# Emitting the FFN drain before the 2:4 mask, splitting the gate projection in two column halves, and issuing two small loads from SP: an eight-core attention and FFN layer

## The chip, the cores and the metric

The kernel runs on all 8 NeuronCores of one Trainium2 chip. Each core takes half of the sequence of one of the four batch entries: 2048 rows of width 2048. The metric is device time in microseconds (us) of the slowest core, from the start to the end of one execution. The engines are called PE (TensorE, matmuls), DVE (VectorE), ACT (ScalarE), POOL (GpSimd) and SP (SyncE, which here only issues DMAs).

## The reference

```python
def _L0_attn_ref(x, Wq, Wv, Wg, Wo, beta, ln_g, ln_b):
    q = (x @ Wq).reshape(B, S, H, Dh)
    v = (x @ Wv).reshape(B, S, H, Dh)
    lam = sigmoid(beta)
    states[s] = lam * states[s - 1] + v[s]
    y = layernorm(q * states) * ln_g + ln_b
    return (y * silu(x @ Wg)) @ Wo

def _L0_ffn_ref(x, w_gate, w_up, w_down):
    h = silu(x @ w_gate) * (x @ w_up)
    # of each 4 neighbours in h, the 2 of largest magnitude stay
    return sparsify_2to4(h) @ w_down

x = x + _layernorm(_L0_attn_ref(_layernorm(x), ...))
x = x + _layernorm(_L0_ffn_ref(_layernorm(x), ...))
```

x is (4, 4096, 2048) in float32, the four attention weights are 2048x2048, w_gate and w_up are 2048x8192, w_down is 8192x2048. (The listing is shortened: the scan is written as its recurrence, the mask as a comment.)

## The kernel before

A core treats its 2048 rows as 16 tiles of 128 rows. A program object `P` takes operations in the order in which the Python code emits them; `P.op(engine, f, reads, writes)` appends to that engine's own list and adds the semaphore waits that the named resources ask for. Each engine then runs its list strictly in that order. So the place of a call in the Python code sets the order of the work on each engine, and a call that is moved changes the order only on the engines on which it stands beside others' work.

The stages, in order:

- Setup, then `load_square_weight` for Wq and Wv: SP loads halves of 128x1024 through four staging buffers, and DVE and ACT cast them in turn to bf16 (L613 and L617).
- `lnab_bcast` (L362 to L380): ln_g and ln_b, one row each, are loaded by DMAs that POOL issues (L363, L375) into the same row of fpool[0]; PE broadcasts each to 128 partitions in psA (L368), and DVE copies it (L373, L379) into stg[0], a staging buffer of the weights. The second load waits for the first broadcast.
- `carry_prologue` (xprev loads, L385), `attn_qv_scan`, then `attn_gate`. In `attn_gate`, for each tile t: 16 transposes (L336) with copies on ACT (L341), the projection of 64 matmuls of 128x512 into psB (L356), the drain of tile t-1 (16 transposes, DVE copies L346, a store by POOL), the load of the next tile of x by SP (L516) and its normalization on DVE (L519), one Silu of 128x2048 on ACT (L536), and the product with the stored attention rows on DVE (L540).
- `attn_out`: the projection with Wo, LayerNorm and residual.
- `ffn`: the 8192 inner columns are cut into 8 chunks of 1024 (`ic`). For each chunk and each tile t, PE does 32 matmuls for gate into psA's lower half (L731), then 32 for up into its upper half (L744); ACT takes the Silu (L736), DVE multiplies it with up into one of three h buffers (L754, "the product"), ACT takes the magnitudes (L759, "Abs"), and DVE works out the 2:4 mask with eight small operations and applies it (L769 to L792, "the mask"). The h buffers are t_mat, l3_mat (l_mat in the rows) and fpool[2] (fp in the rows).
- `drain` handles a tile some iterations later: 8 transposes of h into psA's lower half (L675), two copies of 128x512 to bf16 on ACT (L682), 32 matmuls with w_down into psB (L692, "down"), a DVE copy of psB to a staging buffer (L701), and a POOL DMA that adds it to s_acc in HBM. Drained is tile t-2 (in the last chunk t-1). In the last chunk `drain` also calls `emit_ln4`: reload of the sum from s_acc and of the residual, LayerNorm on DVE and ACT (L310, L313, L315, L318, L652, L656), and the store of the output by SP.
- At the last tile of a chunk, `load_q` loads the next chunk's gate and up weights during the up matmuls of tile 15; the two or one tiles still pending are drained at the start of the next chunk, before `load_fdc` loads w_down. The loads of s_xn3T, from which gate and up work, stand on SP behind all of these.

The call of `drain` in the tile loop stands behind the mask:

```python
P.op("vector", ...)   # L754 the product
P.op("scalar", ...)   # L759 Abs
...                   # L769 to L792 the mask
maxp = 2 if ic < NIC - 1 else 1
if len(pending) >= maxp:
    drain(pending.pop(0))
pending.append((t, ic))
```

Of the kernel before, what the change touches and what calls it, by code (L numbers as in the profile page):

```python
# [19 lines left out]
NIC = I // ICW  # L20
# [121 lines left out]
def build():  # L142
# [205 lines left out]
                    psA[:, half * 1024:(half + 1) * 1024]),  # L348
                    reads=[r_A[half]], writes=[dst_res, r_A[half]])

    def proj_mms(xT_ap, xT_res, w_sb, w_res, psum, psum_res):
        for kc in range(KC):
            def f(t, xT_ap=xT_ap, w_sb=w_sb, psum=psum, kc=kc):
                ins = None
                for n in range(4):
                    ins = t.matmul(psum[:, n * 512:(n + 1) * 512], xT_ap[:, kc, :],  # L356
                                   w_sb[:, kc, n * 512:(n + 1) * 512],
                                   start=(kc == 0), stop=(kc == KC - 1))
                return ins
            P.op("tensor", f, reads=[xT_res, w_res[kc]], writes=psum_res)  # L360

    def lnab_bcast():  # L362
        P.op("gpsimd", lambda g: g.dma_start(out=fpool[0][0:1, :], in_=lng_d[:, :]), dma=True,  # L363
             writes=[r_fp[0]])
        def bc_mm(tt, srcrow):
            ins = None
            for n in range(4):
                ins = tt.matmul(psA[:, n * 512:(n + 1) * 512], ones_row[:],  # L368
                                srcrow[:, n * 512:(n + 1) * 512], start=True, stop=True)
            return ins  # L370
        P.op("tensor", lambda t: bc_mm(t, fpool[0][0:1, :]),
             reads=[r_fp[0], r_const], writes=[r_A[0], r_A[1]])
        P.op("vector", lambda v: v.tensor_copy(lng_bc, psA[:]),  # L373
             reads=[r_A[0], r_A[1]], writes=[r_stg[0], r_A[0], r_A[1]])
        P.op("gpsimd", lambda g: g.dma_start(out=fpool[0][0:1, :], in_=lnb_d[:, :]), dma=True,  # L375
             reads=[r_fp[0]], writes=[r_fp[0]])
        P.op("tensor", lambda t: bc_mm(t, fpool[0][0:1, :]),
             reads=[r_fp[0], r_const], writes=[r_A[0], r_A[1]])
        P.op("vector", lambda v: v.tensor_copy(lnb_bc, psA[:]),  # L379
             reads=[r_A[0], r_A[1]], writes=[r_stg[0], r_A[0], r_A[1], r_fp[0]])  # L380
# [124 lines left out]
    def attn_gate():  # L505
        load_square_weight(wg_d, wslotA, r_wA)

        def drain_ygT(t):
            transpose_tile(fpool[t % 2][:], r_fp[t % 2], bpool[3], r_bp[3],
                           evac_eng="vector")  # L510
            P.op("gpsimd", lambda g, t=t: g.dma_start(out=s_ygT[t], in_=bpool[3][:]),
                 dma=True, reads=[r_bp[3]], writes=[r_sygT[t]])

        def prep(t):
            fx = t % 2
            P.op("sync", lambda s, t=t, fx=fx: s.dma_start(  # L516
                out=fpool[fx][:], in_=x_d[t * 128:(t + 1) * 128, :]), dma=True,
                writes=[r_fp[fx]])
            P.op("vector", lambda v, fx=fx, t=t: v.tensor_scalar(  # L519
                fpool[2][:], fpool[fx][:], ln1m[:, t:t + 1], ln1r[:, t:t + 1],  # L520
                ALU.subtract, ALU.mult),
                reads=[r_fp[fx], r_ln1], writes=[r_fp[2]])

        prep(0)
        pend = None
        for t in range(NT):
            fx = t % 2
            bx = t % 2
            transpose_tile(fpool[2][:], r_fp[2], bpool[bx], r_bp[bx])
            xT = bpool[bx][:].rearrange("p (a b) -> p a b", b=128)  # L530
            proj_mms(xT, r_bp[bx], wslotA, r_wA, psB, [r_B[0], r_B[1]])
            if pend is not None:
                drain_ygT(pend)
            if t + 1 < NT:
                prep(t + 1)
            P.op("scalar", lambda s, fx=fx: s.activation(fpool[fx][:], psB[:], AF.Silu),  # L536
                 reads=[r_B[0], r_B[1]], writes=[r_fp[fx], r_B[0], r_B[1]])
            P.op("gpsimd", lambda g, t=t: g.dma_start(out=bpool[2][:], in_=s_yaff[t]),
                 dma=True, reads=[r_syaff[t]], writes=[r_bp[2]])
            P.op("vector", lambda v, fx=fx: v.tensor_tensor(fpool[fx][:], bpool[2][:],  # L540
                                                            fpool[fx][:], ALU.mult),
                 reads=[r_bp[2]], writes=[r_fp[fx], r_bp[2]])
            pend = t
        drain_ygT(pend)
# [93 lines left out]
    def ffn():  # L638
# [76 lines left out]
        for ic in range(NIC):  # L715
# [3 lines left out]
            for t in range(NT):  # L719
# [19 lines left out]
                for q in range(4):  # L739
# [9 lines left out]
                    if t == NT - 1 and ic + 1 < NIC:  # L749
# [5 lines left out]
                    hsl[:, 0:ICW], psA[:, ICW:2 * ICW],  # L755
                    fpool[fx][:, 0:ICW], ALU.mult),
                     reads=[r_A[1], r_fp[fx]], writes=[rht, r_A[1], r_fp[fx]])
                habs = bpool[2]
                P.op("scalar", lambda s, hsl=hsl: s.activation(habs[:, 0:ICW],  # L759
                                                               hsl[:, 0:ICW], AF.Abs),  # L760
# [31 lines left out]
                P.op("vector", lambda v, cmpm=cmpm, hsl=hsl: v.tensor_tensor(  # L792
                    hsl[:, 0:ICW], hsl[:, 0:ICW], cmpm, ALU.mult),
                     reads=[r_bp[3]], writes=[rht])
                maxp = 2 if ic < NIC - 1 else 1
                if len(pending) >= maxp:
                    drain(pending.pop(0))
                pending.append((t, ic))
        while pending:
            drain(pending.pop(0))  # L800
# [67 lines left out]
```

How the kernel before makes its waits and increments, by code:

```python
            def body(h, ops=ops):  # L116
                for waits, fn, sname, n in ops:
                    for s, v in waits:
                        h.wait_ge(sems[s], v)
                    if fn is not None:
                        ins = fn(h)
                        if sname is not None:
                            ins.then_inc(sems[sname], n)
```

## Time and profile before

| what | us |
|---|---|
| median of two timed runs | 7065.13 (7029.08 and 7101.17) |
| the profiled execution, its own time | 6781.09 |
| its span, first to last instruction, slowest core | 6779.6 |
| spans of the eight cores | 6761.7 to 6779.6 |
| PE matmul busy | 4242.3 (63%) |
| DVE busy | 2060.1 (30%) |
| ACT busy | 1023.9 (15%) |
| POOL busy | 164.9 (2%) |

All durations below are of the profiled execution, which was shorter than both timed runs. Matmuls are pipelined: a group of 32 that lasts 7.07 us hands over to the next after about 6.9 us, so busy time and length of the stages are not the same thing. What counts for a change is the wait that ended last before an engine on the path went on. Idle time of an engine off the path costs nothing.

### The profile page before, as it was taken

Reading aid. Unit: us, or ns where it says so; the run is one execution under the profiler, and the core shown is the slowest. Engines: PE = TensorE matmul, PEld = TensorE weight load, DVE = VectorE, ACT = ScalarE, POOL = GpSimd, SP = SyncE. Lnnn points to the kernel's source line nnn. Section 1 sums busy time; section 2 is a strip of 40 time slices with the busy share of each in tenths; the row PEclk is TensorE's granted clock in tenths of the full one; section 3 lists DMA queues with packets and bytes.
Section 4 is the critical chain, followed back from the end, with each engine's and each line's share of the span. In section 5 each row is a group of like instructions: output and inputs, shape, how many; then the busy total and the mean of one; then the engine's idle time right before and its main releaser. Section 6 shows DMA issues by size and latency. Waiting matters only on the chain.

```text
span 6779.6 us, 51841 instructions; the slowest of 8 cores (6761.7 to 6779.6 us)
## 1 busy us (share of the span) xinstructions
PE 4242.3 (63%) x19374; PEld 2003.4 (30%) x19374; DVE 2060.1 (30%) x2796; ACT 1023.9 (15%) x1161; POOL 164.9 (2%) x234
## 2 busy tenths in 40 slices
PE   0236888457526668678578488488488487434443
PEld 0013444234313334234234244244244243111111
DVE  1523333212224433333333233233233233222222
ACT  2301111111110011111111211211211111111010
POOL 0000000000000000000000000000000000000000
PEclk9999898778768889889899799799799799777776
DMA  5400010222353331432632623623623534522223
GB/s 152 143 16 26 34 38 32 78 96 75 125 176 112 119 108 62 152 93 62 161 83 59 188 56 75 174 56 75 174 59 78 164 66 106 146 82 76 80 73 101
DMA packets 140891, 649.32 MB, mean 96 GB/s; under 512 B 15682, under 2 KB 15714, under 8 KB 107874
## 3 DMA queue, kind: packets, MB, share of 16 engines
q1 hardware_dynamic: 110626, 461.42, 20.8%
q0 software_dynamic: 30016, 184.58, 12.4%
q8 instruction: 156, 2.56, 0.2%
q14 instruction: 93, 0.76, 0.0%
HBM read 453.00 MB, written 192.94 MB: 95 GB/s over the span
## 4 chain that ended last, share of the span: by engine, by line
PE 59%; DMA 20%; DVE 8%; issue 6%; ACT 6%; SPq 1%; DVEq 0%; ACTq 0%; POOL 0%; POOLq 0%
PE psB L692 15%; PE psA L731 14%; PE psA L744 12%; PE psB L356 9%; PE psA L356 5%; DMA stg<-w_up 4%; PE psA L336 2%; DMA stg<-w_down 2%; DMA bp<-s_xn3T 2%; DMA s_acc<-wslotB 2%; DMA stg<-Wv 1%; DVE stats L310 1%; DMA stg<-Wg 1%; DMA stg<-Wo 1%; DMA fp<-s_acc 1%
## 5 line engine op out<-in xcount | busy, mean ns | idle before, releaser
L731 PE MATMUL psA<-wslotA,bp 128*128 128x512 bf16 x4096 | 952.2, 393 | 696.1 <-DMA bp<-s_xn3T 696.1
L744 PE MATMUL psA<-wslotA,bp 128*128 128x512 bf16 x4096 | 904.9, 379 | 0.0
L731 PEld LDWEIGHTS psA<-wslotA,bp 128*128 128x128 bf16 x4096 | 410.1, 101 | 1220.8 <-issue 769.9
L744 PEld LDWEIGHTS psA<-wslotA,bp 128*128 128x128 bf16 x4096 | 400.5, 98 | 483.5
L692 PE MATMUL psB<-wslotB,l_mat 128*128 128x512 bf16 x1440 | 359.7, 414 | 283.8 <-ACT l_mat L682 273.6
L356 PE MATMUL psB<-wslotA,bp 128*128 128x512 bf16 x2048 | 483.6, 400 | 44.2 <-ACT bp L341 44.2
L692 PE MATMUL psB<-wslotB,t_mat 128*128 128x512 bf16 x1472 | 360.1, 407 | 223.9 <-ACT t_mat L682 215.2
L356 PE MATMUL psA<-wslotB,bp 128*128 128x512 bf16 x1536 | 353.3, 393 | 207.9 <-DMA bp<-s_ygT 207.9
L701 DVE COPY wslotB<-psB 128x2048 f32<-128x2048 f32 x128 | 293.3, 2291 | 506.8 <-PE psB L692 506.8
L692 PE MATMUL psB<-wslotB,fp 128*128 128x512 bf16 x1184 | 290.1, 408 | 196.1 <-ACT fp L682 187.4
L736 ACT ACTIVATE fp<-psA 128x1024 f32<-128x1024 f32 x128 | 131.1, 1024 | 1531.4 <-PE psA L731 1531.3
L336 PE MATMUL psA<-ident,fp 128*128 128x128 f32 x768 | 146.1, 371 | 261.9 <-DVE fp L519 211.4
L356 PEld LDWEIGHTS psB<-wslotA,bp 128*128 128x128 bf16 x2048 | 207.0, 102 | 316.6 <-issue 104.0
L692 PEld LDWEIGHTS psB<-wslotB,l_mat 128*128 128x128 bf16 x1440 | 148.0, 105 | 484.0 <-issue 348.9
L613 DVE CAST wslotA<-stg 128x1024 bf16<-128x1024 f32 x160 | 111.0, 694 | 541.7 <-DMA stg<-w_up 313.5
L692 PEld LDWEIGHTS psB<-wslotB,t_mat 128*128 128x128 bf16 x1472 | 149.4, 103 | 422.8 <-issue 280.2
L356 PEld LDWEIGHTS psA<-wslotB,bp 128*128 128x128 bf16 x1536 | 153.9, 101 | 402.8 <-issue 233.6
L617 ACT CAST wslotA<-stg 128x1024 bf16<-128x1024 f32 x160 | 166.9, 1044 | 437.1 <-DMA stg<-w_gate 283.4
L754 DVE TENSOR_TENSOR t_mat<-psA,fp 128x1024 f32<-128x1024 f32 x46 | 56.3, 1224 | 566.7 <-PE psA L744 566.7
L310 DVE BATCH_NORM_STATS2 stats<-fp 128x6 f32<-128x512 f32 x256 | 158.0, 680 | 230.1 <-DMA fp<-s_acc 223.5
L692 PEld LDWEIGHTS psB<-wslotB,fp 128*128 128x128 bf16 x1184 | 120.3, 104 | 356.5 <-issue 241.7
L754 DVE TENSOR_TENSOR l_mat<-psA,fp 128x1024 f32<-128x1024 f32 x45 | 55.1, 1224 | 545.5 <-PE psA L744 545.5
(130 smaller groups left out, 3220.4 us busy)
## 6 DMA issues: line engine op xcount, KB each, us to landing
s_acc<-wslotB POOLq DMA_DIRECT2D x128, 1024.0 KB, 7.9
stg<-w_gate SPq DMA_DIRECT2D x128, 512.0 KB, 5.4
stg<-w_up SPq DMA_DIRECT2D x128, 512.0 KB, 5.7
stg<-w_down SPq DMA_DIRECT2D x128, 512.0 KB, 6.1
bp<-s_xn3T SPq DMA_DIRECT2D x128, 512.0 KB, 3.3
fp<-x SPq DMA_DIRECT2D x48, 1024.0 KB, 5.1
stg<-Wq SPq DMA_DIRECT2D x32, 512.0 KB, 4.7
stg<-Wv SPq DMA_DIRECT2D x32, 512.0 KB, 4.8
```

The source lines that it names most:

```text
L310: ins = v.bn_stats(st6[:, 6 * i:6 * i + 6], src_ap[:, 512 * i:512 * (i + 1)])
L336: ins = t.transpose(psA[:, half * 1024 + j * 128:half * 1024 + (j + 1) * 128], src_ap[:, kc * 128:(kc + 1) * 128], ident[:])
L356: ins = t.matmul(psum[:, n * 512:(n + 1) * 512], xT_ap[:, kc, :], w_sb[:, kc, n * 512:(n + 1) * 512], start=(kc == 0), stop=(kc == KC - 1))
L613: P.op("vector", lambda v, dst_ap=dst_ap, k=k: v.tensor_copy(dst_ap, wstg4[k]), reads=[r_wstg4[k]], writes=[dst_res, r_wstg4[k]])
L617: P.op("scalar", lambda s, dst_ap=dst_ap, k=k: s.copy(dst_ap, wstg4[k]), reads=[r_wstg4[k]], writes=[dst_res, r_wstg4[k]])
L692: ins = tt.matmul(psB[:, n * 512:(n + 1) * 512], hT[:, kc, :], fdc[:, kc, n * 512:(n + 1) * 512], start=(kc == 0), stop=(kc == ICW // 128 ...
L701: P.op("vector", lambda v, ev=ev: v.tensor_copy(ev[:], psB[:]), reads=[r_B[0], r_B[1]], writes=[r_stgF[dk], r_B[0], r_B[1]])
L731: ins = tt.matmul(psA[:, n * 512:(n + 1) * 512], xT[:, kc, :], fgc[:, kc, n * 512:(n + 1) * 512], start=(kc == 0), stop=(kc == KC - 1))
L736: P.op("scalar", lambda s, fx=fx: s.activation(fpool[fx][:, 0:ICW], psA[:, 0:ICW], AF.Silu), reads=[r_A[0]], writes=[r_fp[fx], r_A[0]])
L744: ins = tt.matmul(psA[:, 1024 + n * 512:1024 + (n + 1) * 512], xT[:, kc, :], fuc[:, kc, n * 512:(n + 1) * 512], start=(kc == 0), stop=(kc ...
L754: P.op("vector", lambda v, fx=fx, hsl=hsl: v.tensor_tensor(hsl[:, 0:ICW], psA[:, ICW:2 * ICW], fpool[fx][:, 0:ICW], ALU.mult), reads=[r_A[ ...
```

## The change

Three edits:

1. In `ffn`, the call of `drain` moves up: from behind the mask to between the product and Abs. The list of PE, SP and POOL keeps its order. On ACT the drain's two copies (and, in the last chunk, the LayerNorm's square root) now stand ahead of Abs; on DVE the copy of psB (and, in the last chunk, all of that tile's LayerNorm) now stands ahead of the mask.
2. In `attn_gate` the projection is emitted as two passes of 32 matmuls, columns 0 to 1023, then 1024 to 2047, and the Silu as two halves of 128x1024, each right behind its pass and ahead of the drain.
3. The loads of ln_g and ln_b go from POOL to SP, where they stand behind the 64 loads of Wq and Wv and ahead of those of xprev.

```diff
-    def proj_mms(xT_ap, xT_res, w_sb, w_res, psum, psum_res):
+    def proj_mms(xT_ap, xT_res, w_sb, w_res, psum, psum_res, ns=(0, 4)):
...
-                for n in range(4):
+                for n in range(ns[0], ns[1]):
...
-        P.op("gpsimd", lambda g: g.dma_start(out=fpool[0][0:1, :], in_=lng_d[:, :]), dma=True,
+        P.op("sync", lambda s: s.dma_start(out=fpool[0][0:1, :], in_=lng_d[:, :]), dma=True,
              writes=[r_fp[0]])
...
-        P.op("gpsimd", lambda g: g.dma_start(out=fpool[0][0:1, :], in_=lnb_d[:, :]), dma=True,
+        P.op("sync", lambda s: s.dma_start(out=fpool[0][0:1, :], in_=lnb_d[:, :]), dma=True,
              reads=[r_fp[0]], writes=[r_fp[0]])
...
-            proj_mms(xT, r_bp[bx], wslotA, r_wA, psB, [r_B[0], r_B[1]])
+            proj_mms(xT, r_bp[bx], wslotA, r_wA, psB, [r_B[0]], ns=(0, 2))
+            P.op("scalar", lambda s, fx=fx: s.activation(fpool[fx][:, 0:1024],
+                                                         psB[:, 0:1024], AF.Silu),
+                 reads=[r_B[0]], writes=[r_fp[fx], r_B[0]])
+            proj_mms(xT, r_bp[bx], wslotA, r_wA, psB, [r_B[1]], ns=(2, 4))
+            P.op("scalar", lambda s, fx=fx: s.activation(fpool[fx][:, 1024:2048],
+                                                         psB[:, 1024:2048], AF.Silu),
+                 reads=[r_B[1]], writes=[r_fp[fx], r_B[1]])
             if pend is not None:
                 drain_ygT(pend)
             if t + 1 < NT:
                 prep(t + 1)
-            P.op("scalar", lambda s, fx=fx: s.activation(fpool[fx][:], psB[:], AF.Silu),
-                 reads=[r_B[0], r_B[1]], writes=[r_fp[fx], r_B[0], r_B[1]])
...
                     fpool[fx][:, 0:ICW], ALU.mult),
                      reads=[r_A[1], r_fp[fx]], writes=[rht, r_A[1], r_fp[fx]])
+                maxp = 2 if ic < NIC - 1 else 1
+                if len(pending) >= maxp:
+                    drain(pending.pop(0))
                 habs = bpool[2]
...
-                maxp = 2 if ic < NIC - 1 else 1
-                if len(pending) >= maxp:
-                    drain(pending.pop(0))
                 pending.append((t, ic))
```

In the changed kernel the line numbers after the insertions are higher by 5 to 8: Abs is L767 there, the drain's copies L687, the copy of psB L706, the Silu L741, the product L759, and the mask L777 to L800.

First place, ACT in the middle of a chunk. Two tiles before the change (Silu, Abs, then the two copies of an older tile):

```order
L736 ACTIVATE fp<-psA 128x1024
L759 ACTIVATE bp<-l_mat 128x1024
L682 CAST fp<-psA 128x512 x2
L736 ACTIVATE fp<-psA 128x1024
L759 ACTIVATE bp<-fp 128x1024
L682 CAST t_mat<-psA 128x512 x2
```

The same two tiles after it:

```order
L741 ACTIVATE fp<-psA 128x1024
L687 CAST fp<-psA 128x512 x2
L767 ACTIVATE bp<-l_mat 128x1024
L741 ACTIVATE fp<-psA 128x1024
L687 CAST t_mat<-psA 128x512 x2
L767 ACTIVATE bp<-fp 128x1024
```

The copies of the drained tile (here fp, then t_mat) have moved ahead of Abs of the new tile (l_mat, then fp).

Second place, DVE for one tile in the middle of a chunk. Before the change (the product, the eight operations that make the mask, the one that applies it, then the copy of psB):

```order
L754 TENSOR_TENSOR l_mat<-psA,fp 128x1024
L769 TENSOR_TENSOR bp<-bp 128x256
L772 TENSOR_TENSOR bp<-bp 128x256
L775 TENSOR_TENSOR bp<-bp 128x256
L778 TENSOR_TENSOR bp<-bp 128x256
L781 TENSOR_TENSOR bp<-bp 128x256
L783 TENSOR_TENSOR bp<-bp 128x256
L785 TENSOR_TENSOR bp<-bp 128x256
L789 TENSOR_TENSOR bp<-bp 128x1024
L792 TENSOR_TENSOR l_mat<-l_mat,bp 128x1024
L701 COPY wslotB<-psB 128x2048
```

After it:

```order
L759 TENSOR_TENSOR l_mat<-psA,fp 128x1024
L706 COPY wslotB<-psB 128x2048
L777 TENSOR_TENSOR bp<-bp 128x256
L780 TENSOR_TENSOR bp<-bp 128x256
L783 TENSOR_TENSOR bp<-bp 128x256
L786 TENSOR_TENSOR bp<-bp 128x256
L789 TENSOR_TENSOR bp<-bp 128x256
L791 TENSOR_TENSOR bp<-bp 128x256
L793 TENSOR_TENSOR bp<-bp 128x256
L797 TENSOR_TENSOR bp<-bp 128x1024
L800 TENSOR_TENSOR l_mat<-l_mat,bp 128x1024
```

The copy of psB, which waits for the older tile's down matmuls, now stands between the product and the whole mask.

Third place, ACT at the end of the program: tile 15 of the last chunk and the drains of tiles 14 and 15. Before the change (Silu, Abs, copies of tile 14, square root of tile 14's LayerNorm, copies of tile 15, its square root):

```order
L736 ACTIVATE fp<-psA 128x1024
L759 ACTIVATE bp<-l_mat 128x1024
L682 CAST t_mat<-psA 128x512 x2
L315 ACTIVATE sd_0<-mv,c_eps 128x1
L682 CAST l_mat<-psA 128x512 x2
L315 ACTIVATE sd_1<-mv,c_eps 128x1
```

After it:

```order
L741 ACTIVATE fp<-psA 128x1024
L687 CAST t_mat<-psA 128x512 x2
L315 ACTIVATE sd_0<-mv,c_eps 128x1
L767 ACTIVATE bp<-l_mat 128x1024
L687 CAST l_mat<-psA 128x512 x2
L315 ACTIVATE sd_1<-mv,c_eps 128x1
```

Abs of the last tile now stands behind the square root of the tile before it, and with Abs the mask and the drain of tile 15.

## Rows read from the trace of the kernel before

**Rows 1.** The page: shares of the chain that ended last, and the granted clock in 40 slices.

```profile
PE 59%; DMA 20%; DVE 8%; issue 6%; ACT 6%; SPq 1%; DVEq 0%; ACTq 0%; POOL 0%; POOLq 0%
...
PEclk9999898778768889889899799799799799777776
```

**Rows 2.** Groups by line, the down matmuls: count, busy us, mean ns, idle before, releasers.

```profile
L692 PE MATMUL psB<-wslotB,t_mat 128*128 128x512 bf16 x1472 | 360.1, 407 | 223.9 <-ACT t_mat L682 215.2 <-DVE wslotB L701 8.7
L692 PE MATMUL psB<-wslotB,l_mat 128*128 128x512 bf16 x1440 | 359.7, 414 | 283.8 <-ACT l_mat L682 273.6 <-DVE wslotB L701 7.0 <-DVE bp L775 3.3
L692 PE MATMUL psB<-wslotB,fp 128*128 128x512 bf16 x1184 | 290.1, 408 | 196.1 <-ACT fp L682 187.4 <-DVE wslotB L701 8.7
```

**Rows 3.** Timeline, one tile inside a chunk: start us, length us, engine, line, wait.

```profile
3634.66 1.04 PE L675 MATMUL psA<-ident,t_mat 128*128 128x128 f32 x8
...
3636.26 1.06 ACT L759 ACTIVATE bp<-fp 128x1024 bf16<-128x1024 f32 x1 [7.21 <-DVE fp L754]
3637.22 1.24 ACT L682 CAST t_mat<-psA 128x512 bf16<-128x512 f32 x2
...
3638.71 7.07 PE L692 MATMUL psB<-wslotB,t_mat 128*128 128x512 bf16 x32 [3.01 <-ACT t_mat L682]
...
3642.12 1.23 DVE L792 TENSOR_TENSOR fp<-fp,bp 128x1024 f32<-128x1024 f32 x1
...
3645.96 2.29 DVE L701 COPY wslotB<-psB 128x2048 f32<-128x2048 f32 x1 [2.62 <-PE psB L692]
...
3659.70 1.23 DVE L754 TENSOR_TENSOR t_mat<-psA,fp 128x1024 f32<-128x1024 f32 x1 [11.45 <-PE psA L744]
```

**Rows 4.** Timeline of PE: first and last of the 48 longer down groups.

```profile
2486.15 8.75 PE L692 MATMUL psB<-wslotB,t_mat 128*128 128x512 bf16 x32 [2.90 <-ACT t_mat L682]
...
5718.09 8.75 PE L692 MATMUL psB<-wslotB,t_mat 128*128 128x512 bf16 x32 [3.01 <-ACT t_mat L682]
```

**Rows 5.** Timeline of PE: first and last of the 14 down groups after 1.74 us.

```profile
2875.78 7.07 PE L692 MATMUL psB<-wslotB,fp 128*128 128x512 bf16 x32 [1.74 <-DVE wslotB L701]
...
5811.17 7.07 PE L692 MATMUL psB<-wslotB,t_mat 128*128 128x512 bf16 x32 [1.74 <-DVE wslotB L701]
```

**Rows 6.** Timeline at the border of two chunks: last cast, drains of tiles 13 and 14.

```profile
3833.98 1.04 ACT L617 CAST wslotA<-stg 128x1024 bf16<-128x1024 f32 x1 [1.66 <-DMA stg<-w_gate]
...
3839.70 9.71 PE L692 MATMUL psB<-wslotB,t_mat 128*128 128x512 bf16 x32 [50.07 <-ACT t_mat L682]
...
3849.25 1.04 PE L675 MATMUL psA<-ident,l_mat 128*128 128x128 f32 x8
...
3850.38 1.26 ACT L682 CAST l_mat<-psA 128x512 bf16<-128x512 f32 x2 [10.93 <-PE psA L675]
```

**Rows 7.** Timeline in the last chunk: the LayerNorm's last step, the next tile's gate.

```profile
6271.34 2.29 DVE L656 TENSOR_TENSOR fp<-fp 128x2048 f32<-128x2048 f32 x1 [0.17 <-DVE fp L652]
...
6279.89 9.88 PE L731 MATMUL psA<-wslotA,bp 128*128 128x512 bf16 x32 [31.19 <-DMA bp<-s_xn3T]
```

**Rows 8.** Timeline at the program's end: down of tile 15, LayerNorm of tile 14.

```profile
6740.63 9.91 PE L692 MATMUL psB<-wslotB,l_mat 128*128 128x512 bf16 x32 [21.87 <-ACT l_mat L682]
...
6741.12 2.29 DVE L656 TENSOR_TENSOR fp<-fp 128x2048 f32<-128x2048 f32 x1 [0.17 <-DVE fp L652]
```

**Rows 9.** The page's DMA issues (median us to landing); timeline of the second broadcast and xprev.

```profile
stg<-Wv SPq DMA_DIRECT2D x32, 512.0 KB, 4.8
...
216.63 7.16 PE L368 MATMUL psA<-fp,ones_row 1*128 1x512 f32 x8 [197.80 <-DVE stg L373]
...
226.41 101.16 SPq L385 DMA_DIRECT2D fp<-xprev  x15
```

**Rows 10.** Timeline in the gate stage: the second tile's projection, then a later tile.

```profile
1418.10 15.66 PE L356 MATMUL psB<-wslotA,bp 128*128 128x512 bf16 x64 [3.82 <-ACT bp L341]
...
1715.07 3.64 PE L336 MATMUL psA<-ident,fp 128*128 128x128 f32 x16 [6.77 <-DVE fp L519]
...
1719.96 13.97 PE L356 MATMUL psB<-wslotA,bp 128*128 128x512 bf16 x64 [1.25 <-ACT bp L341]
```

More of the change, by code:

```diff
@@ L349, in transpose_tile, with f @@
                     reads=[r_A[half]], writes=[dst_res, r_A[half]])
-    def proj_mms(xT_ap, xT_res, w_sb, w_res, psum, psum_res):
+    def proj_mms(xT_ap, xT_res, w_sb, w_res, psum, psum_res, ns=(0, 4)):
         for kc in range(KC):
-            def f(t, xT_ap=xT_ap, w_sb=w_sb, psum=psum, kc=kc):
+            def f(t, xT_ap=xT_ap, w_sb=w_sb, psum=psum, kc=kc, ns=ns):
                 ins = None
-                for n in range(4):
+                for n in range(ns[0], ns[1]):
                     ins = t.matmul(psum[:, n * 512:(n + 1) * 512], xT_ap[:, kc, :],
```

## The prediction

> **What bounds the kernel now.** I read the chain that ended last first, because it says whose time counts: PE holds 59% of it, DMA 20%, DVE 8%, ACT 6% [rows 1]. So the question is what PE waits for. The groups by line answer it: the down matmuls waited 223.9 + 283.8 + 196.1 = 704 us, of which 273.6 + 215.2 + 187.4 = 676 us ended with an ACT copy, L682 [rows 2]. That is the only large wait of PE in the FFN which another engine's order decides; the others are DMA at the borders of the chunks, where the clock row dips to 7 between stretches of 9 [rows 1].
>
> Then the timeline, for one tile. PE starts the transposes of the old tile at 3634.66, they last 1.04, and down starts only at 3638.71, after 3.01 us of waiting [rows 3]. In between ACT does Abs of the new tile (from 3636.26), which needed the product on DVE, and only then the copies, from 3637.22. The copies need nothing from Abs: they stand behind it in ACT's list. At the border of two chunks Abs is not in the way of tile 14: there transposes start at 3849.25 and the copies at 3850.38, 1.13 us later [rows 6], against 2.56 us here (3637.22 - 3634.66).
>
> **The change part by part.** *Drain ahead of Abs, inside the chunks.* The copies can start 1.13 instead of 2.56 us after the transposes do, 1.43 less. They now run beside the product, which reads the other half of psA; beside a psB copy on DVE a pair took 1.26 instead of 1.24 [rows 3, 6]. I take 1.41 us a tile. Drains of this form: 13 in each of 7 chunks and 15 in the last, 106. That is 106 x 1.41 = 150 us. PE's wait becomes 3.01 - 1.41 = 1.6 us. Bounds: 0, if the copies found another wait, and 150.
>
> *The clock behind the wait.* 32 down matmuls last 7.07 us at the high level, 2.4 GHz, or 8.75 when the first part runs at 1.2 GHz [rows 3, 4]. After waits of about 3 us 48 of the 91 groups inside chunks 0 to 6 took 8.75. Over all 128 groups the three rows sum to 1009.9 us [rows 2]; 128 x 7.07 is 905, so the low clock costs 105. About 18 of these belong to the seven chunk borders and the end, after waits of 50 and 22 us [rows 6, 8], and stay; 87 stand behind the 3 us waits. The nearest rows to a 1.6 us wait are the 14 down groups that started after 1.74 us behind the same eight transposes: all 14 took 7.07 [rows 5]. I take the whole 87. Bounds: 87, and a loss if lower clock appears in other groups (third rival).
>
> Here a page speaks against me. The Trainium skill (TensorE: Matmul & The Clock Gate, Part 4: PE-mode transpose) says that transposes do not count as PE work for the clock in the way that matmuls do. By it the idle stretch would be 2.6 us with the transposes in it, and the low clock could stay; the sum would lose those 87 us. The 14 rows after 1.74 us had the same transposes and kept the high clock [rows 5], so the trace does not bear it out here.
>
> *What moves behind the psB copy on DVE.* The mask takes 5.9 us: its last operation ends at 3643.35, and it began when Abs ended, at about 3637.4 (3636.26 + 1.06 and a hand-over) [rows 3]. Now it starts when the psB copy is over, 3645.96 + 2.29 = 3648.25, and ends at 3654.1. The next product starts at 3659.70, or 3658.3 with the shorter tile [rows 3]. So 4 us are spare and nothing waits; the tile's own drain is two tiles away. If that cover were gone, each microsecond of lateness would cost 91 us.
>
> *At the borders of chunks.* ACT's last weight cast ends at 3835.02 [rows 6]. The copies of tile 13, whose transposes are long done, now start there and not behind product and Abs: down would start 1.24 + 0.35 later, at 3836.6 instead of 3839.70, 3.1 us sooner. The next thing late is the mask of tile 15, now behind tile 13's psB copy: down ends near 3846.3, the copy 2.5 us later at 3848.8, the mask at 3854.7. PE wants it after tile 14's down, at 3848.9 + 6.9 = 3855.8. It is in time by one microsecond. 7 borders x 3.1 = 22 us; if the mask were late, 7.
>
> *The last chunk.* The mask of tile t now stands behind the whole LayerNorm of tile t-1. That ends at 6273.63; the mask ends 5.9 us later, at 6279.5; the gate matmuls of the next tile start only at 6279.89, since their load of s_xn3T is issued by SP after the output's store [rows 7]. The next product is another 16 us away. Cost nothing; without that cover 15 x 5.9 = 89.
>
> *The end.* For tile 15 there is no next tile to hide it. The LayerNorm of tile 14 ends at 6743.41; before, down of tile 15 was running by then, from 6740.63 [rows 8]. Now the mask ends at 6749.3, transposes at the low clock (twice 1.04) at 6751.5, the copies at 6752.9, and down starts at 6753. A loss of 12, surely between 11 and 13.
>
> *ln_g and ln_b on SP.* Before, the first broadcast was done early, and the second started right behind the first DVE copy, at 216.63, and lasted 7.16; xprev was issued at 226.41 [rows 9]. Now the row of ln_g is issued behind the last load of Wv, so both broadcasts stand on the path. If it lands with its issue, some 4.8 us (a Wv load's time) before that copy could start, 2 us are lost; if it lands a full load later, and ln_b too, nearly 10. The row nearest to it is the Wv load in front of it on the same queue: it lands together with it, and a loss of 7 follows. The Trainium skill (DMA: Bandwidth & Descriptors, Queues, rings and completion order) has descriptors of a ring consumed in order, which gives the same 7; no row here shows two such loads in one ring.
>
> *Gate projection in two passes.* The number of matmuls and weight loads stays. PE's large wait in this stage, 6.77 us, ends with the normalization of the next x tile [rows 10], and Silu is not in it. So 15 tiles gain nothing. Only in tile 1 did ACT's copies stand behind a whole Silu: the projection waited 3.82 instead of 1.25 and took 15.66 instead of 13.97 [rows 10]. I take 3 us of gain, bounds 0 and 4.3. Two halves take 0.16 us more ACT time than one, with ACT idle around them.
>
> *Sum*: -150 - 87 - 22 + 12 + 7 - 3 = -243 us. Against the profiled execution, 6781.1 us (span 6779.6 and 1.5 around it), that is 6538, or -3.6%. The median of the two timed runs, 7065.1, lies 284 us above the profiled execution, and nothing in the trace says why. The waits removed are fixed times, so I put the same 243 us against that median: 6822 us, -3.4%. A measurement of this kernel can tell some 2% from no change.
>
> **The rivals.** *The low clock stays* behind the shorter wait, as the page's rule has it: 243 - 87 = 156 us gained, 6909 on the median. For it: the clock did fall after 2.90 us [rows 4]. Against it: 14 of 14 groups [rows 5].
>
> *A new wait takes the place of the old*: the mask comes too late behind the psB copy, or the last chunk's cover fails. By the prices above, 89 us for the last chunk and 91 for each microsecond in the others: at 1.5 us late, 243 - 89 - 137 = 17 us gained, 7048. For it: only 1 us is spare at the borders. Against it: 4 us inside chunks, 16 in the last.
>
> *The low clock spreads.* PE works more densely on all eight cores, and the granted clock falls in the gate and up groups too. The price is 1.68 us (8.75 - 7.07) for each group of 32, three in each of 128 tiles. Without the 87 us the gain is 156, so it decides from 93 more such groups than now; with 174 more the kernel is 2% slower, 7206 us, and with one in every group of the FFN it would be worse still. For it: the timed runs lie 4% above the profiled one, so PE's speed may depend on the load. Against it: every low group in the rows follows a wait of nearly 3 us or more, and waits only shrink. The Trainium skill (TensorE: Matmul & The Clock Gate, Part 1) describes a limit that lowers the clock of a whole die. 32 matmuls in 7.07 us ran at the full 2.4 GHz, so the profiled execution shows no sign of it.
>
> **How the numbers follow.** Forecast 6822: 0.70. Clock stays low, 6909: 0.17, two thirds of it still beyond 2%. New wait, 7048: 0.08. Clock spreads, 7206 or more: 0.05. Faster by over 2% (under 6924): 0.82; within 2%: 0.13; slower: 0.05. The range goes up to 6910, which takes in the first rival, and down to 6500, since the changed kernel may run like the profiled execution (6538) and each cost may be at its better end; the likeliest case's own range on the median is 6790 to 6850.
>
> **What would show it.** Right: the wait of the down matmuls falls from 3.0 to about 1.6 us, still ended by the ACT copies; down groups of 8.75 are gone; the psB copy stands ahead of the mask and the product still waits for PE alone; a down of the last tile that starts some 12 us later against the LayerNorm before it; xprev issued near 233. Wrong: down groups that still take 8.75; gate or up groups above 7.07 inside a chunk; a product or transposes that wait for the mask.

## The result, and the profile after

| what | us |
|---|---|
| before, median of ten executions | 6898.76 (6782.84 to 7273.48) |
| changed, median of eleven executions | 6608.63 (6540.08 to 7084.52) |
| ratio changed / before, 95% interval | 0.9657 (0.9608 to 0.9706) |
| before, the profiled execution | 6781.09 |
| changed, the profiled execution | 6542.91 (span 6541.4, core 7) |

The changed kernel is faster by 3.4%. In some executions of either kernel the cores of one die, or of both, run at a lower granted clock (before: 0.76 to 0.82 on such a die instead of 0.855) and take up to a tenth longer; the ratio leaves these out, and the numbers below are of executions without that, or, for the kernels with half a copy and with longer transposes, of the die without it.

The two profiled executions differ by 238 us; the prediction's sum is 243. But the predicted time, 6822 us, is 213 us above the changed kernel's median, and against the ten-run median of before it would have been a gain of 1.1%, where 3.4% was measured. Why both are so is the subject of the part behind the experiments.

The page of the changed kernel, its chain that ended last and the granted clock, to be read beside [rows 1]:

```profile
PE 62%; DMA 20%; ACT 6%; DVE 6%; issue 4%; SPq 1%; DVEq 0%; ACTq 0%; POOL 0%; POOLq 0%
...
PEclk9999889868858879979989889799799798766776
```

PE's share rises from 59 to 62%, DVE's falls from 8 to 6. The dips of the clock row at the chunk borders and the low last slices are still there. The groups by line for the down matmuls (x, busy us, mean ns, then idle before and what ended it), beside [rows 2], and the gate matmuls:

```profile
L736 PE MATMUL psA<-wslotA,bp 128*128 128x512 bf16 x4096 | 949.5, 392 | 702.1 <-DMA bp<-s_xn3T 702.1
...
L697 PE MATMUL psB<-wslotB,t_mat 128*128 128x512 bf16 x1472 | 329.6, 382 | 165.5 <-ACT t_mat L687 156.8 <-DVE wslotB L706 8.7
L697 PE MATMUL psB<-wslotB,l_mat 128*128 128x512 bf16 x1440 | 326.5, 386 | 201.2 <-ACT l_mat L687 194.2 <-DVE wslotB L706 7.0
L697 PE MATMUL psB<-wslotB,fp 128*128 128x512 bf16 x1184 | 266.1, 383 | 151.1 <-ACT fp L687 142.4 <-DVE wslotB L706 8.7
```

Two numbers of this view carry the result. The waits of down: 165.5 + 201.2 + 151.1 = 517.8 us, where [rows 2] sum to 703.8: 186 less. The busy time: 329.6 + 326.5 + 266.1 = 922.2, where it was 1009.9: 88 less, and 905 would be all 128 groups at 7.07. The change does not touch gate's wait for s_xn3T, which is now the largest wait of PE in the FFN: 702.1 us, where it was 696.1. The same view of before has:

```profile
L731 PE MATMUL psA<-wslotA,bp 128*128 128x512 bf16 x4096 | 952.2, 393 | 696.1 <-DMA bp<-s_xn3T 696.1
```

One tile inside a chunk, in the timeline (start us, length us, engine, line, in brackets the idle time and what ended it), beside [rows 3]:

```profile
3531.93 1.04 PE L680 MATMUL psA<-ident,fp 128*128 128x128 f32 x8
3532.20 1.22 DVE L759 TENSOR_TENSOR l_mat<-psA,fp 128x1024 f32<-128x1024 f32 x1 [5.69 <-PE psA L749]
3533.05 1.26 ACT L687 CAST fp<-psA 128x512 bf16<-128x512 f32 x2 [6.75 <-PE psA L680]
3534.21 1.06 ACT L767 ACTIVATE bp<-l_mat 128x1024 bf16<-128x1024 f32 x1
...
3534.57 7.07 PE L697 MATMUL psB<-wslotB,fp 128*128 128x512 bf16 x32 [1.60 <-ACT fp L687]
...
3541.81 2.29 DVE L706 COPY wslotB<-psB 128x2048 f32<-128x2048 f32 x1 [8.39 <-PE psB L697]
...
3548.64 1.22 DVE L800 TENSOR_TENSOR l_mat<-l_mat,bp 128x1024 f32<-128x1024 f32 x1
...
3555.56 1.23 DVE L759 TENSOR_TENSOR fp<-psA,fp 128x1024 f32<-128x1024 f32 x1 [5.69 <-PE psA L749]
```

The copies start 1.12 us after the transposes (3533.05 - 3531.93), beside the product and ahead of Abs; down has waited 1.60 us. The psB copy stands ahead of the mask, whose last operation ends at 3549.86, and DVE is idle for 5.69 us before the next product, which waits for PE alone. From product to product it is 23.36 us (3555.56 - 3532.20); before it was 24.77 behind a down group of 7.07 and 26.45 behind one of 8.75. Of the 106 drains inside chunks every one has 7.07; before, 52 of the 106 had 8.75 (48 in chunks 0 to 6 and four in the last).

The program's end, beside [rows 8]:

```profile
6491.52 2.29 DVE L661 TENSOR_TENSOR fp<-fp 128x2048 f32<-128x2048 f32 x1 [0.17 <-DVE fp L657]
...
6498.35 1.23 DVE L800 TENSOR_TENSOR l_mat<-l_mat,bp 128x1024 f32<-128x1024 f32 x1
6499.72 1.94 PE L680 MATMUL psA<-ident,l_mat 128*128 128x128 f32 x8 [30.48 <-DVE l_mat L800]
...
6503.21 8.60 PE L697 MATMUL psB<-wslotB,l_mat 128*128 128x512 bf16 x32 [1.55 <-ACT l_mat L687]
```

Down of tile 15 starts 9.40 us after the LayerNorm of tile 14 has ended (6493.81); before, it started 2.78 us ahead of that end (6743.41). That is the loss of 12 us: the transposes now wait for a mask that has no next tile to hide it.

The loads of ln_g and ln_b, beside [rows 9]:

```profile
203.26 0.38 SPq L363 DMA_DIRECT2D fp<-ln_g  x1
206.38 0.69 DVE L618 CAST wslotB<-stg 128x1024 bf16<-128x1024 f32 x1 [4.72 <-DMA stg<-Wv]
...
206.42 7.16 PE L368 MATMUL psA<-fp,ones_row 1*128 1x512 f32 x8 [195.35 <-DMA fp<-ln_g]
...
213.73 0.23 SPq L375 DMA_DIRECT2D fp<-ln_b  x1
226.01 13.35 SPq L385 DMA_DIRECT2D fp<-xprev  x3
```

The row of ln_g, 8 KB behind 512 KB loads in SP's queue, lands when the last load of Wv does (206.4), as forecast. Before, the last cast of Wv came later:

```profile
213.48 0.69 DVE L613 CAST wslotB<-stg 128x1024 bf16<-128x1024 f32 x1 [4.28 <-DMA stg<-Wv]
```

From the last cast of Wv to the issue of xprev it is 19.6 us (226.01 - 206.38); before it was 12.9 (226.41 - 213.48). So xprev was issued at 226.01 and not near 233: the loss is there, but that cast came 7.1 us sooner in this execution. In the gate stage, beside [rows 10], the second tile's projection waits 1.58 instead of 3.82 and takes 13.97 instead of 15.66:

```profile
1397.09 15.40 PE L356 MATMUL psB<-wslotA,bp 128*128 128x512 bf16 x64 [1.25 <-ACT bp L341]
...
1415.81 13.97 PE L356 MATMUL psB<-wslotA,bp 128*128 128x512 bf16 x64 [1.58 <-ACT bp L341]
...
1438.11 3.33 PE L336 MATMUL psA<-ident,fp 128*128 128x128 f32 x16 [6.57 <-DVE fp L519]
```

But the first tile's projection takes 15.40 here, where it took 13.97, so the pair is only 2.5 us shorter; the later tiles still wait for the normalization, 6.57 us, as before.

### The profile page after: what moved, and what is told of

The parts are those of the page before. It is cut to its first block, busy times and chain, and to the rows that moved or that the text cites. A ratio compares the mean times of both kernels' runs of the same rounds, so it can differ in the third digit from the quotient of the medians.

```text
span 6541.4 us, 51880 instructions; the slowest of 8 cores (6485.9 to 6541.4 us)
## 1 busy us (share of the span) xinstructions
PE 4149.4 (63%) x19374; PEld 1981.2 (30%) x19374; DVE 2049.7 (31%) x2796; ACT 1027.9 (16%) x1177; POOL 162.6 (2%) x232
## 4 chain that ended last, share of the span: by engine, by line
PE 62%; DMA 20%; ACT 6%; DVE 6%; issue 4%; SPq 1%; DVEq 0%; ACTq 0%; POOL 0%; POOLq 0%
PE psA L736 14%; PE psB L697 14%; PE psA L749 13%; PE psB L356 9%; PE psA L356 5%; DMA stg<-w_gate 5%; PE psA L336 2%; DMA stg<-w_down 2%; DMA bp<-s_xn3T 2%; DMA s_acc<-wslotB 2%; PE psA L680 1%; DVE stats L310 1%; DMA stg<-Wo 1%; DMA stg<-Wg 1%; DMA stg<-Wv 1%
## 5 line engine op out<-in xcount | busy, mean ns | idle before, releaser
L736 PE MATMUL psA<-wslotA,bp 128*128 128x512 bf16 x4096 | 949.5, 392 | 702.1 <-DMA bp<-s_xn3T 702.1
L706 DVE COPY wslotB<-psB 128x2048 f32<-128x2048 f32 x128 | 293.3, 2291 | 1025.1 <-PE psB L697 1025.1
L697 PE MATMUL psB<-wslotB,l_mat 128*128 128x512 bf16 x1440 | 326.5, 386 | 201.2 <-ACT l_mat L687 194.2
L697 PE MATMUL psB<-wslotB,t_mat 128*128 128x512 bf16 x1472 | 329.6, 382 | 165.5 <-ACT t_mat L687 156.8
L697 PE MATMUL psB<-wslotB,fp 128*128 128x512 bf16 x1184 | 266.1, 383 | 151.1 <-ACT fp L687 142.4
L741 ACT ACTIVATE fp<-psA 128x1024 f32<-128x1024 f32 x128 | 131.1, 1024 | 1365.0 <-PE psA L736 1364.8
L336 PEld LDWEIGHTS psA<-ident,fp 128*128 128x128 f32 x768 | 133.4, 197 | 275.6 <-issue 272.6
L713 POOL DMA_DIRECT2D s_acc<-wslotB x112 | 95.4, 852 | 3556.8 <-DVE bp L777 2453.2
```

Of the source, the lines that this page charges most:

```text
L336: ins = t.transpose(psA[:, half * 1024 + j * 128:half * 1024 + (j + 1) * 128], src_ap[:, kc * 128:(kc + 1) * 128], ident[:])
L697: ins = tt.matmul(psB[:, n * 512:(n + 1) * 512], hT[:, kc, :], fdc[:, kc, n * 512:(n + 1) * 512], start=(kc == 0), stop=(kc == ICW // 128 ...
L706: P.op("vector", lambda v, ev=ev: v.tensor_copy(ev[:], psB[:]), reads=[r_B[0], r_B[1]], writes=[r_stgF[dk], r_B[0], r_B[1]])
L713: P.op("gpsimd", lambda g, pt=pt, ev=ev: g.dma_start(out=s_acc[pt], in_=ev[:], accum_op=ALU.add), dma=True, reads=[r_stgF[dk]], writes=[r_ ...
L736: ins = tt.matmul(psA[:, n * 512:(n + 1) * 512], xT[:, kc, :], fgc[:, kc, n * 512:(n + 1) * 512], start=(kc == 0), stop=(kc == KC - 1))
L741: P.op("scalar", lambda s, fx=fx: s.activation(fpool[fx][:, 0:ICW], psA[:, 0:ICW], AF.Silu), reads=[r_A[0]], writes=[r_fp[fx], r_A[0]])
```

## The experiments

Two theories stood against each other on what in the diff does the work. *Mine:* the gain is the drain's copies ahead of Abs on ACT, and the clock follows from PE's shorter wait. *Rivals:* the other edits carry a part of it, or DVE's new order does; or the high clock comes from something else than the wait's length.

**Edit 1 alone.** The drain moves up; the gate projection and the two loads stay as before.

```diff
+                maxp = 2 if ic < NIC - 1 else 1
+                if len(pending) >= maxp:
+                    drain(pending.pop(0))
                 habs = bpool[2]
...
-                maxp = 2 if ic < NIC - 1 else 1
-                if len(pending) >= maxp:
-                    drain(pending.pop(0))
```

> Only the drain is moved ahead of Abs; the gate projection and the two small loads are as before. Theory (the order on ACT behind the product is the whole gain): down groups wait 1.6 us and not 3.0, no group of 8.75 inside the chunks, the end loses 12; sum -150 -87 -22 +12 = -247 us against before, ratio 0.964, profile near 6534. Rival (the split projection or the moved loads carry part of the gain): less than 150 us gained, ratio above 0.978.

Measured: 6539.7, 6541.1 and 6542.9 us, beside 6786.2 and 6788.7 of the kernel before on the same chip: a ratio of 0.964 (0.963 to 0.964 between the extremes). Waits of 1.61 us, all 106 groups at 7.07. So edit 1 is the whole gain.

**Edits 2 and 3 alone.** The changed kernel with the drain back behind the mask.

```diff
-                maxp = 2 if ic < NIC - 1 else 1
-                if len(pending) >= maxp:
-                    drain(pending.pop(0))
                 habs = bpool[2]
...
+                maxp = 2 if ic < NIC - 1 else 1
+                if len(pending) >= maxp:
+                    drain(pending.pop(0))
```

> The split projection and the loads on SP without the moved drain. Theory: down groups wait 3.0 us as before, about half of them take 8.75; gate -3, loads +7, sum +4 us, profile near 6785, ratio 1.00. Rival (the split carries part of the gain): 20 us or more faster, ratio below 0.997.

Measured: 6794.9 us, against 6786 to 6789 before. The two edits together cost some 7 us in this single execution; 53 of 106 groups are at 8.75. The gate edit's 2.5 us and the loads' 6.7 make +4; the sign fits, but one execution cannot tell 4 from 7.

**ACT's order alone.** Edits 2 and 3 stay; the drain of the changed kernel is cut in two. Its PE and ACT part goes ahead of Abs; the psB copy, the store and the LayerNorm stay behind the mask. So DVE keeps the order of before.

```diff
                 maxp = 2 if ic < NIC - 1 else 1
+                late = None
                 if len(pending) >= maxp:
-                    drain(pending.pop(0))
+                    late = pending.pop(0)
+                    drain_a(late)
                 habs = bpool[2]
...
+                if late is not None:
+                    drain_b(late)
                 pending.append((t, ic))
```

> As the changed kernel, but the copy of psB, the accumulating DMA and the last chunk's LayerNorm are emitted behind the mask again; only transposes, ACT copies and down matmuls stay ahead of Abs. Theory (ACT's order alone is the cause, DVE's new order is only a cost at the end): waits of 1.6 us, no 8.75 groups, and the end gets its 12 us back: profile near 6531, ratio 0.964 or a little less. Rival (psB copied earlier on DVE is needed too): the wait is above 2 us or is ended by DVE, ratio above 0.975.

Measured: 6531.1 and 6535.3 us. All 106 groups at 7.07, waits of 1.60. ACT's order is thus the cause, and DVE's is a loss of its own, which shows at the end. The timeline of this kernel there:

```profile
6491.09 9.03 PE L697 MATMUL psB<-wslotB,l_mat 128*128 128x512 bf16 x32 [21.87 <-ACT l_mat L687]
...
6491.58 2.29 DVE L661 TENSOR_TENSOR fp<-fp 128x2048 f32<-128x2048 f32 x1 [0.17 <-DVE fp L657]
```

Down of tile 15 starts 2.78 us ahead of the end of that LayerNorm (6493.87) again, to the hundredth as in [rows 8]. The 12 us are back; the two executions are 12 and 8 us shorter than the changed kernel's profiled one.

**The wait made longer by ACT work.** Three kernels put one or two useless copies from psA into a free buffer ahead of the drain's own copies; nothing reads them. This tells how the clock of down follows PE's wait, with the order of the changed kernel kept.

```diff
+            P.op("scalar", lambda s: s.copy(vst[:, 0:1024], psA[:, 0:1024]),
+                 reads=[r_A[0]], writes=[r_vst])
             hT_flat = hflat
```

> The changed kernel with one more ACT copy of 128x1024 out of psA (into an unused buffer) ahead of each drain's two copies: the wait before down grows from 1.6 to about 2.6 us. Theory (the length of the wait decides the clock): low clock comes back in some of the 106 groups inside the chunks, more than none and fewer than the 52 at 3.0 us; time +106 x 1.02 = 108 us and 1.68 for each such group, profile 6650 to 6740. Rival (it went for another reason, such as the denser work as a whole or the transposes counting): none of them, +108 us, 6651.

Measured: 6747.7 us in a single execution, 204.8 more than the changed kernel's profiled one, 8 us above the expected span. (The kernel before took 6806.6 us beside it, some 20 more than its shortest executions, so 8 us say nothing.) Timeline of PE, two neighbouring tiles:

```profile
3528.94 7.07 PE L699 MATMUL psB<-wslotB,fp 128*128 128x512 bf16 x32 [2.73 <-ACT fp L689]
...
3553.39 8.75 PE L699 MATMUL psB<-wslotB,t_mat 128*128 128x512 bf16 x32 [2.70 <-ACT t_mat L689]
```

The wait is 1.11 longer, and now the low clock comes in some groups and not in others: 38 of 120. (The 106 drains inside chunks and 14 at the borders, which waited 1.74 us and now wait longer too; the first drain at each border and the last tile's, which come behind waits of over 20 us, are left out here and below.) By these rows 128 x 1.11 + 38 x 1.68 = 206 us. Over all down groups of the slowest core the waits rose from 517.8 to 651.4 us and the busy time from 922.2 to 984.8, together 196. Mechanism and size agree. The waits alone make 134 to 142 us; the clock makes the other 62 to 64, so a reading that leaves the clock out falls.

Two such copies:

> As the one before with two such copies: the wait is about 3.6 us. Theory: more than half of the 106 groups take 8.75 or longer; +216 us for the copies and over 87 for the clock, profile 6850 to 6935. Rival: no more low groups than at 3.0 us, below 6850.

Measured: 7023.6 us in a single execution, above the expected span: a miss in size. Timeline of PE:

```profile
3519.29 1.04 PE L680 MATMUL psA<-ident,fp 128*128 128x128 f32 x8
3524.02 8.75 PE L701 MATMUL psB<-wslotB,fp 128*128 128x512 bf16 x32 [3.70 <-ACT fp L691]
...
3551.26 8.75 PE L701 MATMUL psB<-wslotB,t_mat 128*128 128x512 bf16 x32 [3.80 <-ACT t_mat L691]
```

After waits of 3.7 to 4.0 us (3.8 in most) only 8 of 120 groups are still at 7.07; 112 are low (8.45 to 8.75). By the rows 128 x 2.15 + 112 x 1.68 = 463 of the 481 us. To stay within the expected span fewer groups would have had to be low; also, the copies delay the border drains as much as those inside chunks.

Half such a copy (128x512), run twice:

> As before with one copy of 128x512: the wait is about 2.2 us. Theory: no group or few at the low clock, +106 x 0.6 = 64 us, profile 6607 to 6640. Rival (low clock sets in at once above 1.74 us): half of the groups, over 6690.

> The same kernel as with one more ACT copy of 128x512 (its earlier executions were disturbed on one die; on the other die the cores' spans were 6633 to 6662 us, with waits of 2.3 us and 11 of 121 groups at 8.75). Theory: the time of the undisturbed die holds for the whole chip, 6640 to 6670 us.

The chip took 6865 and 6876 us at the least, which can't be set beside the expected times. On the die that is read here the cores' spans were 6633 to 6662 and 6627 to 6647 us, where 6607 to 6640 and 6640 to 6670 were expected for the chip. On six of these cores, three in each of the two profiles, 7 to 10 of 120 groups were low, after waits of 2.2 to 2.3 us: more than none, and far from half.

**The wait left alone, the transposes made longer.** The eight transposes of each drain are done two and three times, with the same result each time. PE's wait behind them stays, but the stretch without ordinary matmuls grows.

```diff
-                for j in range(8):
+                for j in list(range(8)) * 3:
                     ins = tt.transpose(psA[:, j * 128:(j + 1) * 128],
```

> The changed kernel, in which each drain does its eight transposes twice (the same result written twice); ACT's copies and the wait behind them stay. Theory (the clock of the down matmuls goes by PE's idle wait, and transposes are work): the wait stays 1.6 us, no down group inside a chunk takes 8.75, and 128 drains cost 1.0 us more each (1.04 for eight transposes, less a hand-over): 6543 + 128 = 6671 us, 6655 to 6690. Rival (transposes do not count as work for the clock, so what decides is the stretch from the last up matmul to the first down matmul): that stretch is 2 x 1.04 + 1.6 = 3.7 us, as with one more ACT copy of 128x1024 (1.04 + 2.7), where 38 of 120 groups took 8.75: about 38 such groups and 6671 + 64 = 6735 us.

> The changed kernel, in which each drain does its eight transposes three times. Theory (idle wait decides): wait 1.6 us, no down group inside a chunk at 8.75, 6543 + 128 x 2.0 = 6799 us, 6775 to 6820. Rival (transposes don't count): the stretch is 3 x 1.04 + 1.6 = 4.7 us, as with two more ACT copies (1.04 + 3.75), where nearly all groups took 8.75: nearly all of the 112 here too, and 6799 + 112 x 1.68 = 6987 us.

Twice: 6782.5 us for the chip at the least, and spans of 6631 to 6643 us on die 0. Three times: 6799.7 us for the chip, inside the expected span by luck only, for on die 0 the spans were 6685 to 6729 us. In both kernels all 120 groups were at 7.07 on cores 1 to 5. On cores 6 and 7 some were low (8 and 9 with three times, about 30 with twice), but in stretches where gate and up groups that had not waited at all took 8.57 us too; so these do not come from the wait. Timeline of PE with three times (core 2):

```profile
3513.51 2.78 PE L680 MATMUL psA<-ident,t_mat 128*128 128x128 f32 x24
3517.90 7.07 PE L697 MATMUL psB<-wslotB,t_mat 128*128 128x512 bf16 x32 [1.60 <-ACT t_mat L687]
```

Here 4.39 us pass between the start of the transposes and of down (3517.90 - 3513.51). With two useless ACT copies it was 4.73 (3524.02 - 3519.29), and nearly every group was low; here none is. So in these rows the low clock follows the time in which PE stands still, and longer transposes did not bring it. The Trainium skill (TensorE: Matmul & The Clock Gate, Part 4: PE-mode transpose) says otherwise, that transposes do not count as busy time of PE in the same way as matmuls. For these fp32 transposes the measurement decides against it.

The spans of die 0 lie below the expected times: a further eight transposes take 0.87 us (1.91 for sixteen against 1.04), not 1.0, so 111 us and not 128 were to be added for the first eight. With three times, core 2 of die 0 also waited less for DMAs: 684.8 us for gate instead of 702.1, and 286.4 us ahead of the first drains at the seven borders instead of 323.1. The counts are the verdict here, not the times.

**Beyond both kernels.** ACT's order as in the third experiment, ln_g and ln_b back on POOL, and, in the last chunk, the load of the next tile's s_xn3T issued ahead of the drain's stores and each LayerNorm one tile later. That aims at the 702 us for which gate waits; no run tells the last two edits apart.

```diff
+                if ic == NIC - 1 and t + 1 < NT:
+                    load_x(t + 1)
                 if late is not None:
                     drain_b(late)
+                while len(ln_pend) > 1:
+                    emit_ln4(ln_pend.pop(0))
...
             if pic == NIC - 1:
-                emit_ln4(pt)
+                ln_pend.append(pt)
```

> As the one before, with ln_g and ln_b on POOL again, and in the last chunk the load of the next tile's s_xn3T is issued ahead of the drain and each LayerNorm runs one tile later. Theory (the 31 us that PE waits for each gate group of the last chunk come from SP's order, where that load stands behind the store of the LayerNorm): the wait goes, a tile of the last chunk takes 24 to 27 us and not 58, 14 x 31 = 434 us less, 7 less at the loads: profile near 6090, ratio about 0.90. Rival (the round trip through HBM or DVE bounds a tile of the last chunk): 40 us or more a tile, 250 us gained at most, ratio above 0.925.

Measured: 6036.4, 6038.7 and 6038.9 us: a ratio of 0.890 (0.889 to 0.890 between the extremes) to the kernel before on the same chip, and some 504 us less than the changed kernel. Groups by line:

```profile
L749 PE MATMUL psA<-wslotA,bp 128*128 128x512 bf16 x4096 | 922.7, 384 | 258.2 <-DMA bp<-s_xn3T 258.2
```

Timeline of the last chunk:

```profile
5767.03 1.04 PE L681 MATMUL psA<-ident,l_mat 128*128 128x128 f32 x8
...
5769.67 7.07 PE L698 MATMUL psB<-wslotB,l_mat 128*128 128x512 bf16 x32 [1.60 <-ACT l_mat L688]
...
5776.58 7.07 PE L749 MATMUL psA<-wslotA,bp 128*128 128x512 bf16 x32
...
5790.39 1.04 PE L681 MATMUL psA<-ident,t_mat 128*128 128x128 f32 x8
```

A tile of the last chunk now takes 23.36 us (5790.39 - 5767.03), as in any other chunk, and gate starts without a wait. Gate's waits fell by 443.9 us and its busy time by 26.8, since groups behind a 31 us wait no longer start at the low clock ([rows 7] had one of 9.88). From the last up matmul to the end of the program it is 50.6 us (5986.8 to 6037.4) instead of 72.2 (6469.2 to 6541.4). With these 21.6 us and the 7 of the loads that is 499 of the 504. The measured time is some 52 us below the expected 6090: the expectation left out the clock behind the waits that go, the same term that I had counted for down (27 us), and took gate's waits and the end some 10 us each too small.

## Why the prediction was right or wrong

**The failed step** is the last one of the sum: "The waits removed are fixed times, so I put the same 243 us against that median: 6822 us". The 243 hold (238.2 between the two profiled executions); the median of two executions, 7065.1, was no base. Over ten executions the median of before is 6898.8, and its four shortest lie at 6783 to 6789, at the profiled execution and not 284 us above it. The changed kernel's four shortest lie at 6540 to 6545, where my own sum against the profiled execution gave 6538; its median over eleven, 6608.6, is far below the 6790 to 6850 of the likeliest case, and inside the whole range only because that was drawn down to 6500 for this base. What lay between 6781 and 7065 was nothing that the trace could price; it was two draws from executions that lie between 6783 and 7273. I saw that nothing in the trace explained those 284 us and took the median none the less; with no reason for them I should have forecast from the execution that had been profiled, and let the median widen the range. The ratio escaped this, since both ends were shifted alike: 6822 / 7065.1 = 0.966, measured 0.9657 (0.9608 to 0.9706). That the third digit agrees is luck: the four shortest executions of each kernel give 0.964, as does the sum against the profiled execution.

**Drain ahead of Abs: right.** Forecast 3.01 - 1.41 = 1.6 us and 150 us in all; measured 1.60 in the tile shown, and 1.49 to 1.64 over the 106 drains inside chunks. In the tile shown 5.7 us are spare between the mask and the next product, not 4, because down and the psB copy start sooner as well. The third experiment shows ACT's order alone to be the cause.

**The clock behind the wait: right.** Forecast 87 us, measured 1009.9 - 922.2 = 87.7. The granted clock is 1.00 over the group of 7.07 us in [rows 3] and 0.80 over those of 8.75 in [rows 4]. Why it went was argued from 14 rows; the added copies show it from the other side. Low groups against PE's wait:

| wait of PE, us | kernel | groups at the low clock |
|---|---|---|
| 1.5 to 1.74 | changed | 0 of 120 |
| 2.2 to 2.3 (few to 2.6) | half a copy more | 7 to 10 of 120, on six cores |
| 2.6 to 3.0 (most 2.7) | one copy more | 38 of 120 |
| 2.9 to 3.3 (most 3.0) | before (drains inside chunks) | 52 of 106 |
| 3.7 to 4.0 (most 3.8) | two copies more | 112 of 120 |
| 1.5 to 1.8, with 2.78 us of transposes ahead | transposes three times | 0 of 120, on each of five cores |

So in these kernels the share of groups that start at 1.2 GHz grows with the wait, with no step in it, and such a group costs up to 1.68 us (8.75 - 7.07) on top of the wait itself. Why of two equal waits (2.73 and 2.70 above) one is followed by 7.07 and one by 8.75, no run here shows.

**Borders of chunks: right in the mechanism, 6.5 us too large.** From the end of ACT's last weight cast to down it is 1.42 to 1.45 us at each of the seven borders, where it was 4.60 to 4.74: 3.2 us less, forecast 3.1. But the seven waits of tile 13 sum to 338.7 us before and 323.1 after, 15.5 less and not 22, since when that cast comes depends on the weights' DMA: single waits after the change lie between 43.4 and 48.4 us. The mask of tile 15 is in time by 1.3 us at each border, forecast 1. The rest of the 186 us by which the waits of down fell is the wait of tile 15 at the end, which went from down (21.87) to the transposes (30.48): 150 + 15.5 + 20.3 = 186.

**The end: right**, 12.2 for 12. **The loads: right**, 6.7 for 7, counted from the last cast of Wv. **Gate in two passes: right in the second tile** (2.24 of wait and 1.69 of clock). The first tile's projection took 1.43 us more, at a mean granted clock of 0.91, but the split does not bring that: with the split it took 13.97 in the profiles of the second and third experiments, without it 16.20 in that of the first. **The last chunk: right**. The mask ends 0.5 us before gate starts (6442.84 and 6443.33; 0.4 was forecast), but gate does not need the mask. What waits for it is the tile's own drain on PE, and the next product, which stands behind it on DVE:

```profile
6441.61 1.23 DVE L800 TENSOR_TENSOR t_mat<-t_mat,bp 128x1024 f32<-128x1024 f32 x1
...
6443.33 9.52 PE L736 MATMUL psA<-wslotA,bp 128*128 128x512 bf16 x32 [31.75 <-DMA bp<-s_xn3T]
...
6459.59 1.04 PE L680 MATMUL psA<-ident,t_mat 128*128 128x128 f32 x8
6459.86 1.23 DVE L759 TENSOR_TENSOR l_mat<-psA,fp 128x1024 f32<-128x1024 f32 x1 [17.02 <-PE psA L749]
```

DVE is idle for 17.02 us between mask and product, and the drain's transposes start 16.75 us after the mask's end. So the cover is the 16 us that the prediction counts against its second rival, and not the 0.5.

Measured by terms: 150 + 87.7 + 15.5 - 12.2 - 6.7 + 2.5 = 236.8 of the 238.2 us. That this closes so well is in part luck: it leaves out the 7.1 us by which the last cast of Wv came sooner and the 6.0 us by which gate's waits grew, and these nearly cancel.

**The rivals.** That the low clock stays is refuted by 0 of 106 groups and, for its reason, by the transposes. A new wait did not come: the product waits for PE alone. The low clock did not spread: gate and up groups inside chunks are at 7.07. (In that rival's sum it takes 177 more low groups, and not 174, to make the kernel 2% slower: (156 + 141) / 1.68.) The low clock of a whole die, of which the profiled execution showed no sign, is in other executions of both kernels and so no effect of the change; that it had lifted the two timed runs of before is likely, but their granted clocks are not on record.

## What to carry to other kernels

On an engine that runs its list strictly in order, put what the bottleneck waits for ahead of what has time, and price it twice: the wait itself, and the matmuls that start at the low clock behind it. Move only that engine's part: moving the whole `drain` also reordered DVE, and that cost 12 us where no next tile hid the mask. And forecast from the execution whose trace is priced; where a median lies far from it with no reason in the trace, it is the spread of the runs, and it belongs into the range and not into the base.

## What the runs showed of the hardware that was not expected

- Waits of PE that differ by 0.03 us are followed by either clock, and from 1.74 to 3.8 us of wait the share of groups that start at 1.2 GHz rises from none to 112 of 120.
- Transposes of fp32 through PE, 2.78 us of them ahead of a 1.6 us wait, did not bring the low clock in any of 120 groups; about the same time spent in a wait for ACT's copies brought it in nearly all.
- One useless ACT copy of 1.01 us cost the kernel 205 us over 128 drains, 1.6 us each: over half as much again as its own length.
